# First routing reordered, its slot table and padding made before the layers' block is left

### Which function is being tuned?

```python
for i in range(4):                       # L = 4
    x = x + attention(layernorm(x), attn_w[i], aproj_w[i])
    x = x + gelu(layernorm(x) @ fc_w[i] + fc_b[i]) @ mproj_w[i] + mproj_b[i]
x = x0 + x                               # x0: the input
logits = layernorm(x) @ router_w + router_b           # first mixture, 8 experts
idx, gate = argmax(logits), max(softmax(logits))
x = x + gate * (layernorm(x) @ expert_w[idx] + expert_b[idx])
...                                      # gated block, second mixture
```

### Which lines change?

The slot table is made by DVE inside the layers' block, right after `place_a(7)`, by a function `slot_tables` that both blocks use. The eight fills of `order1` are issued inside that block too, the even ones by SP and the odd ones by ACT. The orders change: ACT does `norm_a(5)` after the first four gelus of the last chunk; POOL does its `add_in` of some chunks earlier, and `send_a(3)`, `(4)` and `(5)` ahead of `add_in(7)` and `small_a(7)`; DVE takes moments ahead of three `route` steps and does `place_a(6)` ahead of `moments_a(7)`; PE does `ranks_a(6)` ahead of `turn_a(7)`. The second table uses scratch at another place, so that one late weight load waits for it and not two.

```diff
@@ areas(), slot_tables()
-    r["ge"] = w_all[:, at[0]:at[0] + SLOTS * NX].rearrange("p (n x) -> p n x", x=NX)
+    r["ge0"] = w_all[:, at[0]:at[0] + SLOTS * NX].rearrange("p (n x) -> p n x", x=NX)
     r["rt_c"] = piece(EH, CW)
     r["ew"] = piece(EH, NX * E)
     r["eb"] = piece(NX, E)
+    r["ge1"] = w_all[:, at[0] - SLOTS * NX:at[0]].rearrange("p (n x) -> p n x", x=NX)
...
+def slot_tables(dve, V, r, scratch, into, done):
+
+    base, region, slot_no, ge = [r[n] for n in ("base", "region", "slot_no", scratch)]
+    tiles, ends, step_up, owner, row = [r[n] for n in ("tiles", "ends", "step_up", "owner", "row")]
+    end = base[:, 0, :]
+    dve.drain()
+    V.tensor_copy(into["fill_i"][:, :], end[0:1, :])
+    V.tensor_tensor(tiles[:, :], end, region[:, :], ALU.subtract)
+    dve.drain()
+    V.tensor_scalar(tiles[:, :], tiles[:, :], 1.0 / P, 0.5 - 1.0 / (2 * P), ALU.mult, ALU.add)
+    dve.drain()
+    V.tensor_scalar(tiles[:, :], tiles[:, :], ROUND, ROUND, ALU.add, ALU.subtract)
+    dve.drain()
+    V.tensor_scalar(step_up[:, :], tiles[:, :], -float(P), float(REGION), ALU.mult, ALU.add)
+    u, v = tiles, ends[0]
+    for sh in (1, 2, 4):
+        V.tensor_copy(v[:, 0:sh], u[:, 0:sh])
+        V.tensor_tensor(v[:, sh:NX], u[:, sh:NX], u[:, 0:NX - sh], ALU.add)
+        dve.drain()
+        u, v = v, (ends[1] if v is ends[0] else ends[0])
+    V.memset(step_up[:, NX - 1:NX], 2.0 * NX * REGION)
+    V.tensor_tensor(ge[:, :, :], slot_no[:, :].unsqueeze(2).broadcast_to([P, SLOTS, NX]),
+                    u[:, :].unsqueeze(1).broadcast_to([P, SLOTS, NX]), ALU.is_ge)
+    dve.drain()
+    V.tensor_reduce(owner[:, :], ge[:, :, :], AX_X, ALU.add)
+    dve.drain()
+    V.tensor_tensor(ge[:, :, :], ge[:, :, :], step_up[:, :].unsqueeze(1).broadcast_to([P, SLOTS, NX]), ALU.mult)
+    dve.drain()
+    V.tensor_scalar(owner[:, :], owner[:, :], float(NX - 1), None, ALU.min)
+    V.tensor_reduce(row[:, :], ge[:, :, :], AX_X, ALU.add)
+    dve.drain()
+    V.scalar_tensor_tensor(out=row[:, :], in0=slot_no[:, :], scalar=float(P), in1=row[:, :], op0=ALU.mult, op1=ALU.add)
+    V.tensor_copy(into["owner_i"][:, :], owner[0:1, :])
+    dve.drain()
+    V.tensor_scalar(row[:, :], row[:, :], float(NX * REGION), None, ALU.min)
+    dve.drain()
+    V.tensor_copy(into["row_i"][:, :], row[0:1, :]).then_inc(done, 1)
@@ -211,6 +253,12 @@
         def before_view(j, slot):
             return ring[:, j, :, slot, 0:CW]
 
+        def fill(eng, e):
+
+            eng.wait_ge(late["tables"], 1)
+            r = eng.value_load(ints["fill_i"][0:1, e:e + 1], min_val=0, max_val=NX * REGION - P)
+            eng.dma_start(order1[bass.ds(r, P), :], d["c_fill1"]).then_inc(late["fill_1"], 16)
+
         block = ctx.enter_context(nc.Block())
 
         @block.sync
@@ -354,6 +402,9 @@
                 sp.dma_start(r_["x0"][:, c % 2], x_in[:, c]).then_inc(s[f"x0_{c % 2}"], 16)
                 if c == 1:
                     weights()
+            sp.dma_start(order1[NX * REGION:NX * REGION + P, :], d["c_fill1"]).then_inc(late["fill_1"], 16)
+            for e in range(0, NX, 2):
+                fill(sp, e)
 
         @block.tensor
         def _(pe):
@@ -595,8 +646,8 @@
             ranks_a(5)
             logits_a(6)
             mp(n, 1)
+            ranks_a(6)
             turn_a(7)
-            ranks_a(6)
             logits_a(7)
             ranks_a(7)
 
@@ -743,10 +794,10 @@
             norm_a(4)
             exp_a(2)
             evac_a(4)
-            norm_a(5)
             exp_a(3)
             for f in range(FC // 2):
                 gelu(NG - 1, f)
+            norm_a(5)
             evac_a(5)
             exp_a(4)
             for f in range(FC // 2, FC):
@@ -758,6 +809,8 @@
             norm_a(7)
             evac_a(7)
             exp_a(7)
+            for e in range(1, NX, 2):
+                fill(act, e)
 
         @block.gpsimd
         def _(pool):
@@ -893,11 +946,23 @@
             add_in(2)
             rstd(NG - 1, 2)
             small_a(2)
-            for c in range(3, NC):
-                add_in(c)
-                send_a(c - 3)
-                small_a(c)
-            for c in range(NC - 3, NC):
+            add_in(3)
+            add_in(4)
+            small_a(3)
+            send_a(0)
+            add_in(5)
+            small_a(4)
+            send_a(1)
+            small_a(5)
+            send_a(2)
+            add_in(6)
+            small_a(6)
+            send_a(3)
+            send_a(4)
+            send_a(5)
+            add_in(7)
+            small_a(7)
+            for c in range(6, NC):
                 send_a(c)
 
         @block.vector
@@ -1147,14 +1212,14 @@
             route(1)
             low2(NG - 1, 0)
             low2(NG - 1, 1)
+            moments_a(3)
             route(2)
-            moments_a(3)
             add(NG - 2, 0, "mp_pe", "res2")
+            moments_a(4)
             route(3)
-            moments_a(4)
             add(NG - 2, 1, "mp_pe", "res2")
+            moments_a(5)
             route(4)
-            moments_a(5)
             route(5)
             moments_a(6)
             route(6)
@@ -1162,12 +1227,13 @@
             choose_a(6)
             add(NG - 1, 0, "mp_pe", "res2")
             add(NG - 1, 1, "mp_pe", "res2")
+            place_a(6)
             moments_a(7)
-            route(8)
-            route(9)
-
-
-def tail(nc, d, out, w_all, late, order1, ident, bank):
+            choose_a(7)
+            place_a(7)
+            slot_tables(dve, nc.vector, r_, "ge0", ints, late["tables"])
+
...
             def small_in(to, what, done):
                 sp.dma_start(to, what, allow_slow_non_contiguous=True).then_inc(s[done], 16)
 
-            sp.dma_start(order1[NX * REGION:NX * REGION + P, :], d["c_fill1"]).then_inc(s["fill_1"], 16)
             sp.dma_start(order2[NX * REGION:NX * REGION + P, :], d["c_fill2"]).then_inc(s["fill_2"], 16)
...
-            fill(0, order1, "c_fill1", "fill_1")
...
             for e in range(NX // 2, NX):
-                if e == NX - 2:
+                if e == NX - 1:
                     pool.wait_ge(s["tables"], 2)
                 load(pool, e, "w_late")
...
-            def tables(i):
...
-            tables(0)
-            dve.drain()
             V.tensor_copy(base[:, 0, :], region[:, :])
...
-            tables(1)
+            slot_tables(dve, V, r_, "ge1", ints_1, s["tables"])
```

More of the change, by code:

```diff
@@ L112, in areas @@
                         ("pick", (CT, NX)), ("mx", (CT,)), ("gate", (CT,)), ("valid", (CT,)), ("dest", (CT,)), ("stat", (CT, 6)),
-                        ("mv_a", (NT, 2)), ("sc_a", (NT,)), ("ve_a", (NT,)), ("half", (3, CT))):
+                        ("mv_a", (NT, 2)), ("sc_a", (NT,)), ("ve_a", (NT,)), ("half", (3, CT)), ("tiles", (NX,)), ("ends0", (NX,)), ("ends1", (NX,)), ("step_up", (NX,)), ("owner", (SLOTS,)),
+                        ("row", (SLOTS,))):
         r[name] = piece(*shape)
+    r["ends"] = [r["ends0"], r["ends1"]]
@@ L115, in areas @@
     assert at[0] <= NX * XW
     return r
-def attention(nc, d, x, w_all, late, order1, ident, pair, bank):
+def slot_tables(dve, V, r, scratch, into, done):
[34 more added lines that the diff above has]
+    V.tensor_copy(into["row_i"][:, :], row[0:1, :]).then_inc(done, 1)
@@ L121, in attention @@
+def attention(nc, d, x, w_all, late, order1, ints, ident, pair, bank):
     with ExitStack() as ctx:
@@ L1164, in _, with tail @@
             add(NG - 1, 1, "mp_pe", "res2")
+            place_a(6)
             moments_a(7)
-            route(8)
-            route(9)
-def tail(nc, d, out, w_all, late, order1, ident, bank):
+            choose_a(7)
+            place_a(7)
+            slot_tables(dve, nc.vector, r_, "ge0", ints, late["tables"])
+def tail(nc, d, out, w_all, late, order1, ints_, ident, bank):
     with ExitStack() as ctx:
@@ L1189, in tail @@
         su, sv, rt_c, ew, eb = [r_[n] for n in "su sv rt_c ew eb".split()]
-        uv_whole, ge, low, ones, slot_no, region, prio = [r_[n] for n in "uv_whole ge low ones slot_no region prio".split()]
+        uv_whole, low, ones, slot_no, region, prio = [r_[n] for n in "uv_whole low ones slot_no region prio".split()]
         rw, rb, base, lg, ex, pick = [r_[n] for n in "rw rb base lg ex pick".split()]
@@ L1235, in tail @@
         cc = [sb(f"cc{i}", NCH * CT) for i in range(3)]
[L1236 to L1240, removed]
         tokens = sb("tokens", NCH * CT)
@@ L1247, in tail @@
         toki = ints("toki", P, 2)
[L1248 to L1252, removed]
+        names = """ow_in at_in e2_in uv_hi fill_2 in1_a in1_b in1_c in1_d rows_0 xs0_pe xs0_act y0_pe y0_dve l0_dve
             moments_b small_b rows_b ahead turned_b hi_b lo_b u_pe u_act prod o_pe o_dve ob_done uv_lo
@@ L1258, in tail @@
         s.update(late)
+        ints_1 = {n: ints(n + "1", 1, width) for n, width in (("fill_i", NX), ("owner_i", SLOTS), ("row_i", SLOTS))}
+        owner_i, row_i, fill_i = [[q[n] for q in (ints_, ints_1)] for n in ("owner_i", "row_i", "fill_i")]
```

(13 more changed lines are left out.)

### Where does the old version spend its time?

One profiled execution on the slowest core, in us unless ns is written; L12 is line 12 of the kernel. 1 busy time (PEld: TensorE's weight loads), 2 busy tenths in 40 slices (PEclk: granted clock), 3 DMA queues, 4 the chain that ended last, 5 costly groups with the idle time before them and its releaser, 6 DMA issues. The chain is left out here.

```text
span 2462.9 us, 30113 instructions
## 1 busy us (share of the span) xinstructions
PE 2161.2 (88%) x8896; PEld 1575.0 (64%) x8897; DVE 1679.6 (68%) x2812; ACT 1266.0 (51%) x2187; POOL 1462.1 (59%) x1133
## 2 busy tenths in 40 slices
PE   4567999999999999999999999887159998499998
PEld 2235677677667667767767776776148887267665
DVE  3688898988899898888888988842225666222222
ACT  4445665665665666566666566333035664133332
POOL 2786778777877876887886787743324665211111
PEclk9769999999999999999999999988569999699999
DMA  5311112113112112211212111140323111511110
GB/s 158 95 57 35 43 43 65 44 35 95 35 43 67 41 43 69 60 35 56 60 35 77 50 46 43 37 142 31 70 62 128 49 62 62 207 45 49 51 49 23
DMA packets 113319, 153.62 MB, mean 62 GB/s; under 512 B 31467, under 2 KB 70143, under 8 KB 112640
## 3 DMA queue, kind: packets, MB, share of 16 engines
q1 hardware_dynamic: 104480, 126.71, 17.4%
q0 software_dynamic: 8704, 25.28, 2.8%
HBM read 82.37 MB, written 25.56 MB: 44 GB/s over the span
## 5 line engine op out<-in xcount | busy, mean ns | idle before, releaser
L496 PE MATMUL bank<-mp_w,hid 128*128 128x256 f32 x2048 | 454.8, 380 | 0.0
L413 PE MATMUL bank<-xt,at_w 128*128 128x512 f32 x768 | 379.6, 634 | 55.1 <-DVE cosv L925 52.5
L496 PEld LDWEIGHTS bank<-mp_w,hid 128*128 128x128 f32 x2048 | 390.8, 191 | 55.1
L1059 DVE TENSOR_TENSOR double<-double,tu 128x1024 f32<-128x1024 f32 x320 | 391.9, 1225 | 15.3 <-DVE double L1059 1.8
L413 PEld LDWEIGHTS bank<-xt,at_w 128*128 128x128 f32 x768 | 148.5, 201 | 244.0 <-issue 144.1
L614 ACT ACTIVATE cosv<-bank,bt 128x512 f32<-128x512 f32 x192 | 130.7, 681 | 309.4 <-PE bank L413 296.6
L645 ACT ACTIVATE hid<-bank,fcb 128x512 f32<-128x512 f32 x256 | 172.9, 688 | 140.2 <-PE bank L476 139.8
L474 PE MATMUL bank<-xt_hi,fc_hi 128*128 128x512 f32 x512 | 216.4, 423 | 29.8 <-ACT hid L645 23.1
L1750 POOL DMA_INDIRECT out<-last,toki x39 | 38.0, 975 | 275.6 <-DVE last L1971 267.0
L476 PE MATMUL bank<-xt_hi,fc_lo 128*128 128x512 f32 x512 | 201.2, 393 | 0.0
L475 PE MATMUL bank<-xt_lo,fc_hi 128*128 128x512 f32 x512 | 200.9, 392 | 0.0
(11 more groups left out here) (235 smaller groups left out, 4792.8 us busy)
## 6 DMA issues: line engine op xcount, KB each, us to landing
rol<-ring SPq DMA_DIRECT2D x96, 448.0 KB, 3.4
filt<-c_filter SPq DMA_DIRECT2D x32, 512.0 KB, 4.0
w_all<-L_ffn_W SPq DMA_DIRECT2D x8, 1024.0 KB, 6.4
w_all<-L_ffn_W POOLq DMA_DIRECT2D x8, 1024.0 KB, 7.3
rol<-ring SPq DMA_DIRECT2D x192, 32.0 KB, 3.0
in<-order SPq DMA_DIRECT2D x39, 130.0 KB, 2.1
last<-order SPq DMA_DIRECT2D x39, 129.0 KB, 2.1
last<-order SPq DMA_DIRECT2D x39, 128.0 KB, 2.1
```

Source lines behind the costliest of these rows:

```text
L413: mm = pe.matmul(C[i % 2], at_w[:, k, j, P * e:P * e + P], xt1[:, k, :], start=(k == 0), stop=(k == EH - 1))
L496: mm = pe.matmul(D[b][:, t * E:(t + 1) * E], hid[:, f, at:at + P], mp_w[:, f, :], start=False, stop=(t == 1 and f == FC - 1))
L1059: V.tensor_tensor(o, i0, i1, f).then_inc(s["ham_step"], 1)
```

### How long did it take before?

| what | value |
|---|---|
| time, median of 3 runs | 2469.48 us (2466.6 to 2469.97) |
| profiled execution, own time | 2464.72 us |
| its span | 2462.9 us |
| PE busy in the span | 2161.2 us (88%) |
| DVE, ACT, POOL busy | 1679.6, 1266.0, 1462.1 us |
| mean granted clock of PE | 0.941 |
| PE busy, 1752 to 1786 us | 0.00 of 34 us |
| PE busy, 1786 to 1826 us | 17.31 of 40 us |

### What was expected?

The prediction took a serial hand-over between the blocks, not an engine, as the bound. Its terms 8 + 3.2 + 14 made 25 us, 24 after small queueing losses, so 2469.5 us became 2445.5, 2436 to 2456 in 8 of 10 cases.

### Did it help?

New time over old: 0.9877, so faster.

The changed kernel takes 2438.86 us (median of 4 runs, 2438.45 to 2439.05) against 2469.39 us for the kernel before (2466.6 to 2469.97): 30.5 us or 1.2% less, a ratio of 0.9877 with a 95% interval of 0.9862 to 0.9892. The forecast was 2445.5 us with a range of 2436 to 2456.

A forecast was written before the change was run, and what follows sets the result against it.

The forecast's parts named there:

- freed gelus: First term, last chunk on ACT: gelus ahead of norm_a(5) no longer wait for POOL, shortening PE's wait for hid; 8 us.
- scatters moved out of the way: Second term, POOL after moments_a(7): send_a moved ahead lets small_a(7) start sooner; 3.2 us.
- the slot table and the fills: Third term, after place_a(7): table and order1's fills made inside the layers' block, first rows 14 us earlier.
- the leaving of the block: End of the layers' block: 3.1 us to leave, counted after the fills in the third term.
- the small loads and the first read: Tail's small loads and order1's first read still queue as before; small losses, taking the sum from 25 to 24 us.
- The prediction's way to a slower kernel: Waits for norm_a(5) and place_a(6) cost 10 us, late fills 12, block left later: 2475 us; slower given 0.02.

### Why was the prediction right, and which of its terms were off?

The prediction added three terms, 8 us for freed gelus, 3.2 us for scatters moved out of the way, 14 us for the slot table and the fills, and forecast 24 us less. The kernel took 30.5 us less (2469.39 to 2438.86 us). The cause it named is the cause: the serial hand-over between the two blocks got shorter. From the layers' last product step on DVE to ACT's first row of `order1` the trace shows 181.6 us before and 153.3 after, 28.3 less; what follows takes 675.2 and 675.7 us. The size of each of the three terms came out differently, and the first one named only one of two causes.

**The table and the fills are the larger part: 15.9 us, where 14 were forecast.** With the orders of before and only table and fills moved, the kernel took 2453.6 us against 2468.8, 15.2 less. From the end of `place_a(7)`, DVE's placing of the last chunk's tokens, to the first row it took 27.6 us, exactly as in the whole change, against 43.5 before. With the table inside the block but the fills late again, that stretch is 36.5 us (2448.5 us in all). So the table is worth 7.0 us and the early fills on two engines 8.9.

- The table took 5.0 us, as forecast (1733.66 to 1738.68 us in the trace). Its multiply fell from 4.07 to 0.48 us. Where the table stood late, beside POOL's subtraction for `uv_lo`, the multiply took 4.07 us in all four traces, the kernel with the new orders alone among them. By the Trainium skill, SBUF — State Buffer, Who interferes with whom, DVE and GpSimd share one pair of ports, held by one at a time. The trace agrees: in the kernel before, POOL's subtraction ended at 1759.66 us and the multiply at 1760.01.
- The fills took 4.5 us for four on each of SP and ACT, where eight on SP took 9.5; 4.8 were forecast. By the Trainium skill, DMA: Bandwidth & Descriptors, Issuing engines are not separate DMA queues, issuing from several engines saves only the issuing time. The trace agrees: it is issue time that stood on the path here.
- The step that missed is the leaving of the block. The forecast put 3.1 us of it behind the fills, since DVE started 3.1 us after POOL's last scatter before. In the changed kernel the second block starts 0.85 us after the last fill (1744.19 to 1745.04 us). With the fills late it starts 3.07 us after POOL's last scatter again (1737.91 to 1740.98). So the 3 us go with POOL's scatters, and they passed while SP and ACT issued the fills. That is 2.2 us more than forecast. What POOL does in them, no run here shows.
- The prediction held back 1 us for the small loads and the first read. Some 0.6 us of it was used: from the end of the last fill (before) or the start of the second block (changed) to the first row it took 15.7 us before and 16.2 after, where SP still issues one more padding transfer, of 0.54 us, ahead of the loads.

**The orders brought 12.4 us, where 8 + 3.2 were forecast, and the split was wrong.** With the orders alone the kernel took 2455.2 us against 2468.8.

- Up to DVE's last add the gain is 11.2 us, not 8 (11.5 with the orders alone, 11.2 with the fills late). The prediction laid it to one swap on ACT, the gelus of the last chunk ahead of `norm_a(5)`, which normalises chunk 5. Put into the kernel before by itself, that swap gives 8.9 us by time and 7.7 by the trace, so its size was right. But it isn't what the changed kernel lives on: with the swap taken back there, the time is 2440.4 us, 1.5 above. ACT had waited 8.34 us because `small_a(5)`, the scales of chunk 5, stood behind four scatters on POOL, and `moments_a(5)`, which they are made from, behind a routing step on DVE. The change moves both, and then ACT waits 0.56 us even in the old order. POOL's order by itself is not enough: it leaves PE waiting 7.43 us, since DVE's moments still come late. Either way of freeing the gelus works, and they don't add.
- The 11.2 us can be counted on PE. Until the first of the matmuls that feed the gelus of the last chunk (1668.49 us before, 1669.86 in the changed kernel) 0.5 us was gained. From there to the start of the last group of matmuls ahead of the last add (1713.10, 1703.69), PE's waits are 13.5 us before and 4.5 after, 9.0 less: the long one fell from 10.97 to 2.45, one for a later gelu from 1.95 to 0.84, and a new one of 0.61 stands ahead of the transposes of chunk 5. Without the waits the same work takes 31.1 and 29.3 us, 1.8 less.
- These 1.8 us go with stretches at the lower of PE's two clock levels (1.2 GHz), and the long wait is not the only thing that they follow. After the 10.97 us the next twelve matmuls took 5.0 us in the kernel before (granted clock 0.54); after 2.45 us they took 2.9 in the changed kernel (1.00). But there a later stretch, after a wait of 0.61 us, is at 0.51 and costs about 1.2 us, and in the kernel before with the swap alone the clock was 0.51 after a wait of 1.86 us. So how much of the 1.8 us belongs to the shorter wait stays open.

The window of the kernel before (from and to in us, length, busy time and count of PE, PE's weight loads, DVE, ACT and POOL, then the granted clock, the DMA share and GB/s):

```profile
1682.44:1687.42 4.98, 4.98 (x12) 3.93 (x13) 0.00 (x0) 1.21 (x2) 0.00 (x0) 0.54 0.00 0
```

Two of the changed kernel:

```profile
1675.29:1678.15 2.86, 2.86 (x12) 2.37 (x13) 0.00 (x0) 1.22 (x2) 2.24 (x4) 1.00 0.26 93
1682.20:1685.00 2.80, 2.80 (x10) 2.24 (x9) 2.26 (x11) 2.32 (x3) 0.14 (x1) 0.51 0.00 0
```

And the kernel before with only `norm_a(5)` moved behind the gelus:

```profile
1675.61:1679.00 3.39, 3.39 (x8) 2.71 (x9) 0.94 (x8) 1.02 (x2) 2.63 (x5) 0.51 0.22 79
```

- Behind the last add the gain is 1.2 us, not 3.2. The prediction said that `small_a(7)`, the scales of the last chunk, would start as soon as `moments_a(7)` ends; it does. It took the moments to end as early as before; they don't, because the change also puts `place_a(6)` ahead of them on DVE. From the last add to `small_a(7)` it is 7.65 us before, 6.47 after, and 4.53 in the kernel before with POOL's order alone, where `place_a(6)` stands behind the moments. That is the 3.1 us that was forecast; `place_a(6)` takes 1.9 of it back. One of its copies took 2.25 us beside POOL's `add_in(7)`, where it took 0.14 to 0.34 before. At 0.14 us, an estimate from these rows, `place_a(6)` would have ended at about 1713.8 us, ahead of `add_in(7)` (1713.98), for which the moments wait in any case, so the slow copy alone would account for the 1.9 us. From `small_a(7)` to the end of `place_a(7)` it is 15.7 us in both kernels, so the swap on PE, `ranks_a(6)` ahead of `turn_a(7)`, gained nothing there.

The prediction's way to a slower kernel, 2475 us, had this right in small: `norm_a(5)` and `place_a(6)` do hold others up, PE by 0.61 us and the last scales by 1.9, and not by 10. The fills were all issued 10.5 us after `place_a(7)`, where the forecast had 10.8.

The terms came to 11.2, 1.2 and 15.9 us, together 28.3, where 8, 3.2 and 14 had been put down, 25.2, less 1 for queueing. The errors of the first and the third term outweigh that of the second. That the first term held at all is in part luck: the earlier scales would have brought nearly all of it without the swap that it was laid to. The other 2.2 us up to the measured 30.5 are not explained by these traces. Single traces differ by as much: eight matmuls ahead of the change took 3.67 us in the trace of the kernel before and 5.37 in that of the changed one, and the kernel before by itself ranges over 7 us (2463.0 to 2470.3), its profiled execution at 2464.7 us, 4.7 less than its median.

### What carries over to other kernels?

At a hand-over between two stages, list for each engine what it issues there in order, and ask of every wait on the path which instruction stands in front of the one that would end it; here four scatters of 5 us together stood in front of scales that took 2, and a placement of 4.5 us, moved ahead, delayed others by 1.9. Two fixes for the same wait need not add: with the scales made early, moving the gelus ahead of them was worth 1.5 us and not 8.9. Work that is needed only after a block, such as a table or padding, can be done inside it, beside the slowest engine's leaving; here that was worth 15.9 us, with the issue time halved by a second issuing engine (9.5 to 4.5 us).

### What did the runs show of the hardware?

Leaving the block took 3.1 us after POOL's last indirect scatter (before, with the orders alone, with the fills late), but in the changed kernel 0.85 us after the last fill that SP and ACT issued, when POOL had been done for 4.7 us. A DVE copy of 128x4 took 2.25 us beside a POOL addition of 2.34 us. After a wait of 11 us PE's next twelve matmuls took 2.1 us longer than after a wait of 2.45 us, at the lower clock; but the lower clock was also granted after a wait of 1.86 us, and eight matmuls that no edit touches took 3.67 us in five traces and 5.37 at a clock of 0.68 in three.
